# Values, probabilities and cumulative gates as 16-bit halves in a fused gated-attention block

**Profiler page.** The page is one execution under the profiler, slowest core; times in us unless marked ns, Lnnn a source line. Parts: engine busy times, 40 slices in busy tenths (PEclk is TensorE's granted clock), DMA queues, the critical chain, the costliest instruction groups (busy, mean ns, idle before and its releaser), DMA issues.

```text
span 312.8 us, 6157 instructions; the slowest of 8 cores (311.7 to 312.8 us)
## 1 busy us (share of the span) xinstructions
PE 296.8 (95%) x2164; PEld 172.5 (55%) x2164; DVE 242.0 (77%) x439; ACT 188.7 (60%) x584; POOL 77.1 (25%) x75
## 2 busy tenths in 40 slices
PE   0987799999999999999999999999999999999995
PEld 0367674764764855855756656655454444445542
DVE  5897786899899899899899899747564999656331
ACT  6986654579879979889889889856522000021100
POOL 0699910184212231240200000073030000001130
PEclk9999999999999999999999999999999999999999
DMA  5920899997616607606616500699919980000003
GB/s 130 310 74 5 218 304 350 273 339 220 192 68 180 220 6 202 203 1 201 203 13 203 189 3 1 193 296 358 328 56 313 310 291 12 0 0 2 0 2 134
DMA packets 10367, 50.09 MB, mean 160 GB/s; under 512 B 1536, under 2 KB 2176, under 8 KB 8288
## 3 DMA queue, kind: packets, MB, share of 16 engines
q1 hardware_dynamic: 10080, 49.29, 50.6%
q10 hardware_dynamic: 256, 0.40, 0.6%
HBM read 48.64 MB, written 1.05 MB: 159 GB/s over the span
## 4 chain that ended last, share of the span: by engine, by line
PE 85%; DVE 6%; ACT 3%; DMA 2%; POOL 2%; issue 1%; ACTq 0%; DVEq 0%; POOLq 0%
PE bank L1143 18%; PE bank L791 13%; PE bank L792 12%; PE bank L793 12%; PE bank L904 3%; PE bank L887 3%; PE bank L1179 2%; PE bank L1178 2%; PE bank L1180 2%; PE bank L261 2%; PE bank L841 2%; PE bank L843 2%; DMA base_parts<-in_outer 2%; PE bank L284 2%; PE bank L885 2%; DVE group L651 1%
## 5 line engine op out<-in xcount | busy, mean ns | idle before, releaser
L791 PE MATMUL bank<-group,x_high 128*128 128x256 bf16 (+1 forms) x256 | 84.0, 328 | 1.0 <-DVE x_low L554 1.0
L792 PE MATMUL bank<-group,x_high 128*128 128x256 f16 (+1 forms) x256 | 83.8, 327 | 0.0
L793 PE MATMUL bank<-group,x_low 128*128 128x256 bf16 (+1 forms) x256 | 83.8, 327 | 0.0
L651 DVE TENSOR_TENSOR group<-group 128x1536 f16<-128x1536 f32 x24 | 42.6, 1775 | 0.0
L705 POOL TENSOR_TENSOR base_parts<-base_parts 128x512 f16<-128x512 f32 x16 | 22.6, 1437 | 59.8 <-DVE work L1065 59.8
L791 PEld LDWEIGHTS bank<-group,x_high 128*128 128x128 f16 x256 | 24.9, 97 | 21.7 <-issue 8.2
L657 ACT ACTIVATE group<-group 128x1536 bf16<-128x1536 bf16 x24 | 35.3, 1495 | 0.0
L793 PEld LDWEIGHTS bank<-group,x_low 128*128 128x128 f16 x256 | 24.9, 97 | 17.2
L1143 PE MATMUL bank<-group,oT 128*128 128x512 bf16 (+1 forms) x144 | 33.3, 387 | 0.0
L792 PEld LDWEIGHTS bank<-group,x_high 128*128 128x128 f16 x256 | 24.9, 97 | 13.7
L705 POOL TENSOR_TENSOR group<-group 128x512 f16<-128x512 f32 x12 | 12.3, 1052 | 67.5 <-DMA group<-in_wo 52.0
(11 more groups left out here) (198 smaller groups left out, 577.1 us busy)
## 6 DMA issues: line engine op xcount, KB each, us to landing
group<-in_wqkv SPq DMA_DIRECT2D x32, 768.0 KB, 6.2
group<-in_wo SPq DMA_DIRECT2D x9, 1024.0 KB, 13.0
base_parts<-in_wo SPq DMA_DIRECT2D x7, 1024.0 KB, 26.5
group<-in_base SPq DMA_DIRECT2D x8, 512.0 KB, 7.7
out_rows<-h_rows SPq DMA_DIRECT2D x4, 256.0 KB, 2.0
ag<-in_ag SPq DMA_DIRECT2D x1, 544.0 KB, 24.2
bias<-in_base_b SPq DMA_DIRECT2D x1, 512.0 KB, 23.0
lb<-in_lb SPq DMA_DIRECT2D x1, 512.0 KB, 25.4
```

The source lines that it names most:

```text
L651: nc.vector.tensor_tensor(packed(g, i)[1], words, halves(words)[0], ALU.subtract).then_inc(w_ready, 1)
L791: mm(out, xh[:, c, tok], wv[0], start=(c == first), stop=False, skip_group_check=True)
L792: mm(out, xh[:, c, tok], wv[1], start=False, stop=False, skip_group_check=True)
L793: last = mm(out, xl[:, c, tok], wv[0], start=False, stop=(c == KC - 1), skip_group_check=True)
```

**Old kernel.**

- time, median of 3 runs: 315.09 us (314.9 to 315.25)
- the profiled execution's own time: 314.54 us
- its span, slowest core: 312.8 us (cores 311.7 to 312.8)
- TensorE busy: 296.8 us, 95%
- VectorE busy: 242.0 us, 77%
- ScalarE busy: 188.7 us, 60%
- GpSimd busy: 77.1 us, 25%
- granted TensorE clock: 1.0 on all cores
- chain that ended last: TensorE 85%, VectorE 6%, ScalarE 3%

**Task.**

```python
h = _L0_tok_ref(A_abslog, A_phase, x, 1024)                  # rows from complex exponentials
h = h + attn(_layernorm(h), Wq, Wk, Wv, Wo)
h = h + ffn(_layernorm(h), ...)                              # base product, 8 LoRA experts, top 2

def attn(hidden_states, Wq, Wk, Wv, Wo):                     # 32 query heads, 8 key heads, D = 128, n = 64
    q, k, v = hidden_states @ Wq, hidden_states @ Wk, hidden_states @ Wv
    g = k                                                    # the gates are the keys
    qs, ks_ = softmax(q), softmax(k)
    gs = log_sigmoid(g) / 16.0
    o_lin = gla_scan(qs, ks_, v, gs)                         # S = S * exp(g_t) + k_t v_t ; o_t = q_t S
    y = sliding_window_attn(rope(q), rope(k), v)             # causal softmax within 64 positions
    o_ = (0.5 * y + 0.5 * o_lin).astype(bfloat16).astype(float32)
    return o_ @ Wo
```

**Change tried.** The values leave PSUM as an f16 copy `VH` (ScalarE) and its rest `VL` (VectorE); the keys are copied alone. The transposed probabilities `PT` stay fp32 and get an f16 copy `PTH` (ScalarE) and a rest `PTL` (GpSimd). The product with the values becomes three 16-bit products for each half of the rows. The gates are used as their bf16 high half, read in place, and an f16 rest that GpSimd writes into the low half; G becomes two 16-bit products with a bf16 copy of `cum`. GpSimd now goes through the loop too, and its splits of the output weights and of two small matrices are placed behind its rest of the probabilities, at listed turns. The copies of weights on ScalarE that stood behind "ke" (the keys' exponential) now stand behind "ph" (the new copy), both ahead of "d" (exponentials of G).

```diff
@@ -70,8 +70,9 @@
 WO_SLOTS = WO_EARLY + 3 * WO_PER
 WO_POOL = 7
 WO_PARTS = 4
-POOL_PER_STEP = 2
-WO_SECOND, WO_RATE = 12, 3
+WO_TURNS = {1 + x // 2: (x, x + 1) for x in range(0, WO_EARLY * WO_PARTS, 2)}
+WO_TURNS.update({13: range(16, 22), 14: range(22, 25), 15: range(25, 28)})
+AUX_TURNS = {9: "ag", 10: "lb"}
 BASE_AFTER = [WO_EARLY + c // 2 for c in range(KC)]
 
 
...
@@ -696,17 +696,14 @@
         words = slots[x % WO_SLOTS]
         eng.wait_ge(wo_in[x % WO_SLOTS], 16 * (x // WO_SLOTS + 1))
         n = N // parts
-        if parts > 1:
-            part = x * WO_PARTS + i
-            turn = 1 + part // POOL_PER_STEP if x < WO_EARLY else WO_SECOND + (part - WO_EARLY * WO_PARTS) // WO_RATE
-            eng.wait_ge(m.kt_copied, min(turn + 1, STEPS))
         part = words[:, i * n:(i + 1) * n]
         high, rest = halves(part)
         last = engine.tensor_tensor(rest, part, high, ALU.subtract)
         if i == parts - 1:
             last.then_inc(done, 1)
 
-    def low_pool(pool, x, i):
+    def low_pool(pool, x, i, turn):
+        pool.wait_ge(m.kt_copied, turn + 1)
         low(pool, nc.gpsimd, x, wo_first, WO_PARTS, i)
 
     def low_dve(dve, x):
@@ -721,10 +718,10 @@
 
 def attention_stage(nc, io, m):
     sem, bank = m.sem, m.bank
-    ident, rope, masks, cum, xh, xl = m.ident, m.rope, m.masks, m.cum, m.xh, m.xl
+    ident, rope, masks, xh, xl = m.ident, m.rope, m.masks, m.xh, m.xl
     W = Region(m.work, m.work_words)
-    KV = W.take(2, TILES, KVW)
-    K, V = KV[:, :, :, 0:DH], KV[:, :, :, DH:KVW]
+    K = W.take(2, TILES, DH)
+    VH, VL = (W.take(2, TILES, DH, dt=F16) for _ in range(2))
     kx, gate, Ek, eGn = (W.take(TILES, DH) for _ in range(4))
     eG, KR, KD = (W.take(2, TILES, DH) for _ in range(3))
     kt1, kt2 = (W.take(TILES, 2, DH // 2) for _ in range(2))
@@ -737,6 +734,8 @@
     KRT, KDT = W.take(2, P, dt=F16), W.take(P)
     Lm, Es, PR = (W.take(2, 4, POS) for _ in range(3))
     PT = W.take(2, H2 * P)
+    PTH, PTL = (W.take(2, H2 * P, dt=F16) for _ in range(2))
+    gate_halves = halves(gate.rearrange("p t d -> p (t d)"))
     QP, KVP = bank[0:2], bank[2][:].rearrange("p (t d) -> p t d", t=TILES)
     TQ, TE = (bank[i][:].rearrange("p (h d) -> p h d", h=GRP) for i in (3, 4))
     KG = bank[5][:].rearrange("p (i d) -> p i d", i=4)
@@ -746,9 +745,9 @@
     OP = [bank[i][:, 0:GRP * POS].rearrange("p (h t) -> p h t", h=GRP) for i in (7, 4)]
     own = lambda b: slice(b * POS, (b + 1) * POS)
 
-    kv_done, kv_copied, q_done = sem("kv_done"), sem("kv_copied"), sem("q_done")
-    qmax_ready, q_read, qexp_done, q_roped, qrs_ready, q_decayed = (sem(n) for n in
-        ("qmax_ready", "q_read", "qexp_done", "q_roped", "qrs_ready", "q_decayed"))
+    kv_done, kv_copied, v_high, v_low, q_done = (sem(n) for n in ("kv_done", "kv_copied", "v_high", "v_low", "q_done"))
+    qmax_ready, q_read, qexp_done, q_roped, qrs_ready, q_shared, q_decayed = (sem(n) for n in
+        ("qmax_ready", "q_read", "qexp_done", "q_roped", "qrs_ready", "q_shared", "q_decayed"))
     kmax_ready, kexp_done, k_terms, k_roped, krs_ready, k_decayed = (sem(n) for n in
         ("kmax_ready", "kexp_done", "k_terms", "k_roped", "krs_ready", "k_decayed"))
     kabs_done, knegexp_done, kln_done, gate_ready, G_done, eG_done = (sem(n) for n in
@@ -757,12 +756,13 @@
         ("t_done", "kt_done", "qt_copied", "kt_high", "kt_copied", "qt_low"))
     sc_done, smax_ready, sexp_done, srs_ready, p_ready = (sem(n) for n in
         ("sc_done", "smax_ready", "sexp_done", "srs_ready", "p_ready"))
-    pt_done, pt_copied, o_done, o_copied = (sem(n) for n in ("pt_done", "pt_copied", "o_done", "o_copied"))
-    mask_ready, q_shared = sem("mask_ready"), sem("q_shared")
+    pt_done, pt_copied, pt_high, pt_low, o_done, o_copied = (sem(n) for n in
+        ("pt_done", "pt_copied", "pt_high", "pt_low", "o_done", "o_copied"))
+    masks_ready, gate_low = sem("masks_ready"), sem("gate_low")
 
     m.kv_copied, m.q_done, m.o_copied, m.q_read, m.qexp_done, m.qt_copied, m.qt_low = (
         kv_copied, q_done, o_copied, q_read, qexp_done, qt_copied, qt_low)
-    m.eG_done = eG_done
+    m.eG_done, m.v_low = eG_done, v_low
     m.kt_copied, m.pt_copied, m.kt_high = kt_copied, pt_copied, kt_high
 
     def run(even, odd, fns, beside):
@@ -779,7 +779,22 @@
     def constants_low(pool):
 
         pool.wait_ge(m.consts_in, 48)
-        nc.gpsimd.tensor_copy(m.maskb[:], masks[:, 0, :]).then_inc(mask_ready, 1)
+        nc.gpsimd.tensor_copy(m.maskb[:], masks[:, 0, :]).then_inc(masks_ready, 1)
+        nc.gpsimd.tensor_copy(m.cumb[:], m.cum[:]).then_inc(masks_ready, 1)
+
+    def gpsimd(pool, beside):
+        g_ = nc.gpsimd
+
+        def g_low(g):
+            pool.wait_ge(gate_ready, g + 1)
+            g_.tensor_tensor(gate_halves[1], gate.rearrange("p t d -> p (t d)"), gate_halves[0], ALU.subtract).then_inc(gate_low, 1)
+
+        def p_low(n, p):
+            pool.wait_ge(pt_high, n + 1)
+            positive(pool, o_done, n - 1)
+            g_.tensor_tensor(PTL[:, p], PT[:, p], PTH[:, p], ALU.subtract).then_inc(pt_low, 1)
+
+        run([("gl", None), ("pl", 2)], [("pl", 2)], {"gl": g_low, "pl": p_low}, beside)
 
     def tensor(pe, beside):
         mm = nc.tensor.matmul
@@ -796,6 +811,7 @@
         def kv(g, t, pieces):
             if pieces[0] == 0:
                 positive(pe, kv_copied, g)
+                positive(pe, v_low, g)
             for i in pieces:
                 m.weights_split(pe, g, i)
                 last = project(KVP[:, t, :], g, t, slice(QW, GW), range(2 * i, 2 * i + 2))
@@ -862,17 +878,19 @@
             q(n, p, range(KC - 2, KC)).then_inc(q_done, 1)
 
         def cumulate(g):
-            pe.wait_ge(gate_ready, g + 1)
+            pe.wait_ge(gate_low, g + 1)
             if g == 0:
+                pe.wait_ge(masks_ready, 2)
                 pe.wait_ge(m.kept_rows, 2 * TILES)
             positive(pe, eG_done, g)
             positive(pe, kt_copied, TILES * g)
-            mm(G.rearrange("p t d -> p (t d)"), cum[:], gate[:].rearrange("p t d -> p (t d)"), start=True, stop=True,
-               skip_group_check=True).then_inc(G_done, 1)
+            for i in range(2):
+                last = mm(G.rearrange("p t d -> p (t d)"), m.cumb[:], gate_halves[i], start=(i == 0), stop=(i == 1), skip_group_check=True)
+            last.then_inc(G_done, 1)
 
         def scores(n, p):
             if n == 0:
-                pe.wait_ge(mask_ready, 1)
+                pe.wait_ge(masks_ready, 2)
             positive(pe, pt_copied, n)
             mm(SC, m.identb[:], m.maskb[:].unsqueeze(1).broadcast_to([P, 4, POS]), start=True, stop=False, skip_group_check=True)
             pe.wait_ge(qt_copied, 2 * (n + 1))
@@ -897,12 +915,14 @@
 
         def values(n, p):
 
-            pe.wait_ge(pt_copied, n + 1)
+            pe.wait_ge(pt_low, n + 1)
+            pe.wait_ge(v_low, n // TILES + 1)
             pe.wait_ge(qt_copied, 2 * min(n + V_LAG, STEPS))
             positive(pe, o_copied, n)
-            for b in range(2):
-                last = mm(OP[b].rearrange("p h t -> p (h t)"), V[own(b), (n // TILES) % 2, n % TILES, :], PT[own(b), p, :],
-                          start=True, stop=True, skip_group_check=True)
+            for i, (x, y) in enumerate(((VH, PTH), (VL, PTH), (VH, PTL))):
+                for b in range(2):
+                    last = mm(OP[b].rearrange("p h t -> p (h t)"), x[own(b), (n // TILES) % 2, n % TILES, :], y[own(b), p, :],
+                              start=(i == 0), stop=(i == 2), skip_group_check=True)
             last.then_inc(o_done, 1)
 
         pe.wait_ge(m.consts_in, 48)
@@ -943,7 +963,8 @@
                 act.wait_ge(k_roped, g - 1)
                 act.wait_ge(gate_ready, g - 1)
                 act.wait_ge(o_done, TILES * (g - 1))
-            a(KV[:, g % 2], KVP, ACT.Copy).then_inc(kv_copied, 1)
+            a(K[:, g % 2], KVP[:, :, 0:DH], ACT.Copy).then_inc(kv_copied, 1)
+            a(VH[:, g % 2], KVP[:, :, DH:KVW], ACT.Copy).then_inc(v_high, 1)
 
         def gates(g):
             act.wait_ge(kv_copied, g + 1)
@@ -977,6 +998,11 @@
             a(eG[:, g % 2], G, ACT.Exp)
             a(eGn, G, ACT.Exp, scale=-1.0).then_inc(eG_done, 1)
 
+        def p_high(n, p):
+            act.wait_ge(pt_copied, n + 1)
+            positive(act, o_done, n - 1)
+            a(PTH[:, p], PT[:, p], ACT.Copy).then_inc(pt_high, 1)
+
         def o_copy(n, p):
             act.wait_ge(o_done, n + 1)
             g, t = n // TILES, n % TILES
@@ -986,9 +1012,9 @@
                 last = a(dst, OP[b].rearrange("p h (x j) -> p h x j", x=HH), ACT.Copy, scale=0.5)
             last.then_inc(o_copied, 1)
 
-        run([("qe", 1), ("se", 2), ("qn", 1), ("o", 3), ("kvc", None), ("kg", None), ("tc", 1), ("ke", None), ("d", None)],
-            [("qe", 1), ("se", 2), ("qn", 1), ("o", 3), ("tc", 1)],
```

(50 more changed lines are left out.)

**Outcome.** Change in run time: +7.3%.

| | before | after |
|---|---|---|
| time, median of 4 runs | 315.0 us | 338.05 us |
| ratio | | 1.0734 (95% interval 1.0713 to 1.0756) |
| span of the slowest core | 312.8 us | 336.3 us |
| TensorE busy | 296.8 us | 294.0 us |
| GpSimd busy | 77.1 us | 114.3 us |

A forecast was written before the change was run, and what follows sets the result against it. TensorE was taken to set the attention loop's pace. Its work falls by about 8 us, most of it held back, leaving 1.5 to 2 us from the first and last pairs and the tail: 313.6 us, range 310.0 to 316.3 us.

The forecast's parts named there:

- terms for TensorE, ScalarE and VectorE: Attention loop: TensorE's work falls about 8 us; ScalarE's new copy costs 0.28 us, VectorE's rest of the values about 0.33 us.
- Removed work on TensorE: Attention loop: sum saves 0.41 us a group, values product 0.3 us a step; about 8 us over 8 groups, 16 steps.
- Gain held back in the odd step: Second step of each pair: TensorE has no slack behind VectorE's queries' decay; six weight-copying pairs gain close to nothing.
- First and last pairs and the tail keep 1.5 to 2 us: Where ScalarE has room, the first and last pairs and the tail keep 1.5 to 2 us.
- The forecast way to be slower: Six short products run one after another (0.65 us), stretch still grows 0.3 us, six pairs: 316.3 us; slower chance 0.22.

**Why the prediction was wrong.**

The prediction of 313.6 us (310.0 to 316.3) missed by 24 us, and its chances had slower at 0.22. The measured time was 338.05 us, against 315.0 us before.

**The main cause, which the prediction left out: GpSimd was put on the critical path beside a VectorE that runs a row of instructions with two operands from SBUF.** The sum in the prediction had terms for TensorE, ScalarE and VectorE, and none for the new step on GpSimd, and it called the tail a place that would keep a gain. In the last step of the attention the rest of the probabilities, 256 elements per partition on GpSimd, took 20.9 us in place of 0.63 us, and TensorE waited 20.15 us for it. VectorE had started ten weight splits in a row (18.8 us for the eight of the output weights, 2.5 us for the first two of the base weights), each reading an fp32 weight and its own high half from SBUF; GpSimd's instruction, issued 0.6 us after the first, ended 0.46 us after the tenth. The row ended there because the next base weights had not arrived. Two runs show that this is the cause. With VectorE held back until the rest was written, the rest took 0.63 us and the kernel 1.0084 of the time before. With one split ahead of it, it took 2.45 us, again ending 0.45 us after VectorE did. Two more narrow down what it is in VectorE's instructions. With VectorE's eight splits replaced by eight maxima over the same words (one input, one word per partition written, 2.2 us each, no gap), the rest took 0.63 us and the kernel 315.45 us, beside 315.43 us before. Replaced by products with a constant (one input, but 1.2 us each, so at double rate), the rest took 11.8 us. The Trainium skill, in "SBUF — State Buffer", section "Who interferes with whom", states that a VectorE instruction with two SBUF inputs contends with a GpSimd instruction that reads SBUF, as does one in a two-port mode. The traces agree with the first by the 20.9 us, and with the second as far as the double rate of the products is that mode. That it is VectorE's second read and not its writes is the Trainium skill's statement; the maxima changed both. The Trainium skill's summary in "SBUF — State Buffer", "Summary: rules for kernel authors", has the loser blocked until the first one finishes; measured, the loser stayed out for ten instructions, so the measurement decides here.

The trace of the kernel before already held the warning. Timelines of GpSimd and VectorE:

```profile
114.94 3.64 POOL L705 TENSOR_TENSOR base_parts<-base_parts 128x512 f16<-128x512 f32 x2 [8.51 <-DVE work L1065]
126.91 2.04 POOL L705 TENSOR_TENSOR base_parts<-base_parts 128x512 f16<-128x512 f32 x2 [8.33 <-DVE work L1065]
...
239.90 12.57 DVE L705 TENSOR_TENSOR group<-group 128x2048 f16<-128x2048 f32 x5
252.35 7.59 DVE L705 TENSOR_TENSOR base_parts<-base_parts 128x2048 f16<-128x2048 f32 x3
...
260.98 8.91 DVE L635 TENSOR_TENSOR group<-group 128x1024 f16<-128x1024 f32 x7
```

At the end of the attention VectorE ran its splits from 239.9 to 269.9 us without a gap, and in the loop a pair of GpSimd splits took 2.04 us in odd steps and 3.6 us in even ones, where a VectorE split ran beside them. Nothing waited for GpSimd then, so no wait pointed at it.

**The clock.** TensorE's pause also cost about 1.7 us behind it: the granted clock was at 0.50 (1.2 GHz) from 250 to 265 us and 0.78 in the 5 us after, and the stretch from the last product with the values to the end took 73.3 us in place of 71.5. With VectorE held back, and so without the pause, the granted clock was 1.00 from 245 to 265 us and that stretch took 71.4 us. The prediction had no such term, as it had no pause.

**Removed work on TensorE: right in kind, a little too large.** The sum of the gates went from 0.63 to 0.33 us (0.22 was forecast; the next product starts 0.33 us after the first of the two). The product with the values went from 0.64 to 0.45 us (0.35 forecast). Six products at the 0.11 us that one follows another would take 0.65 us, so the short ones do run partly beside each other on the two halves of the rows. That is 5.4 us in all (8 x 0.30 + 16 x 0.19), not 8.

**Gain held back in the odd step: right.** The forecast was that the queries' decay on VectorE, which had no slack, would hold TensorE, so that the six pairs of steps that also copy weights gain close to nothing. TensorE now waits 0.53 us there in the pairs in which GpSimd has no early weight parts (0.83 to 1.01 us in the others), and such a pair takes 22.56 us, 22.53 before.

**First and last pairs and the tail keep 1.5 to 2 us: too large, and given back elsewhere in the loop.** With GpSimd's early weight parts writing only, and VectorE held back in the tail, the loop took 157.0 us from the first to the last group's exponentials, where the cores of the kernel before, on another chip, took 157.6 to 158.4 us: 0.6 to 1.4 us less. The last pair of that stretch took 21.9 us in place of 22.5 to 22.8 us, but the first took 22.3 us, where six of the eight cores had taken 21.9 us before, and the stretch behind the last product kept its length (71.4 us, 71.5 before). In the changed kernel the loop took 158.9 us. The difference is the same collision the other way round: the parts now stand behind the rest of the probabilities, start ahead of a VectorE weight split, and stretch it from 1.75 to 2.60 us, in the stretch of VectorE that has no slack. Pairs of steps were 23.0 us with such parts and 22.56 us without. The prediction had no term for the parts' new place.

**The forecast way to be slower** (short products one after another, 316.3 us) did not occur. What stays open: the changed kernel with VectorE held back measured 0.6 us above what was expected of it. Its cores 0 to 3 took 1.1 us more than with the kernel before (medians of 313.5 and 312.4 us), as expected, and its cores 4 to 7 2.7 us more (316.7 and 314.0). In the profiled execution those four took 23.5 to 23.6 us for the loop's first pair of steps, the others 22.3 us; why is not shown.

**What to carry to other kernels.**

Before a step is moved to GpSimd, look at what VectorE does at that moment, not at GpSimd's busy share (25% here): if VectorE has instructions with two SBUF operands or at double rate in a row, the GpSimd step can last until that row ends, and its price is the length of the row (20.9 us for 0.63 us of work). In the loop here the row was one split long, and the step took 1.6 us. Let VectorE wait for the short step at the start of such a row, which cost it 1.2 us off the path; and place GpSimd's own filler so that it doesn't start just ahead of a VectorE instruction that has no slack. A duration that differs for the same shape in the trace of before (2.04 and 3.6 us) is the sign to look for.

**What was unexpected of the hardware.**

- GpSimd did not get in at the boundaries between back-to-back VectorE splits: it stayed out for ten of them (20.9 us) on all eight cores. With VectorE instructions of 1.2 us it stayed out for 11.8 us on seven cores, and on one its step took 2.4 us.
- It needs no gap on VectorE: in the loop its step ended 0.49 us behind a split, while VectorE went on with instructions that read at most one operand from SBUF, and beside eight maxima in a row it took 0.63 us.
- Whichever is first holds the other up: a pair of GpSimd splits that started ahead of it stretched a VectorE split from 1.75 to 2.60 us. With GpSimd only writing the same places, which overlapped the split for 0.18 us, it took 1.75 us.
- Multiplying fp32 words by a constant into 16-bit words with a stride of two took 1.2 us for 2048 elements, half the time of the difference of two operands.
